# A ring of gathered rows with twelve slots, later one-hots, and table gathers split by the first self loop, in a graph network with experts

## What was changed

The ring of gathered rows grows from 8 to 12 slots in both layers; in layer one the four new slots lie in the room of four blocks of the next layer's rows, and ScalarE waits for their return before it writes those blocks. Only 24 of the 45 table gathers stay ahead of the first self loop; the other 21 are issued one per step from step 14, and VectorE waits for the tables at step 46 (it was 30). The one-hots of the gathered items come later in VectorE's program (14 steps after the event that frees their buffer, it was 2; in layer two 6 slots, it was 1, with three buffers, it was two). Events are spaced by items and no longer evenly by events, and the first lies at step 50 (it was 44). In layer two the expert dots of VectorE use four scratch rows in turn (eight before).

```diff
-TAKE_RING = 8
+TAKE_RING, TAKE_OWN = 12, 8
...
-TAKE_HOTS, HOT_LAG = 3, 10
+TAKE_HOTS, HOT_LAG, HOT_SLOTS = 3, 14, 6
...
-TAKE_FROM, TAKE_END = 44, 505
-TAKE_AT = [TAKE_FROM + i * (TAKE_END - TAKE_FROM) // len(EVENTS) for i in range(len(EVENTS))]
+TAKE_FROM, TAKE_END = 50, 505
+TAKE_AT = [TAKE_FROM + items[0] * (TAKE_END - TAKE_FROM) // len(TAKES) for items in TAKES_OF]
+TABLES_FIRST, TABLES_AT, TABLES_DONE = 24, 14, 46
...
+            before, items = TAKES_OF[events[0]][0], TAKES_OF[events[-1]][0] - TAKES_OF[events[0]][0]
             for n in events:
-                self.takes[n] = begin + (n - events[0]) * (end + 1 - begin) // len(events)
+                self.takes[n] = begin + (TAKES_OF[n][0] - before) * (end - begin) // items
...
+        lent = [*range(DENSE - TAKE_RING + TAKE_OWN + 1, DENSE), BLOCKS - 1]
+        def took(r):
+            return own_slots[:, r, :] if r < TAKE_OWN else k.rows[1][:, lent[r - TAKE_OWN], :]
+        def given_back(b):
+            r = TAKE_OWN + lent.index(b)
+            return EVENT_OF[max(i for i in range(len(TAKES)) if i % TAKE_RING == r)] + 1
...
-            for s in range(QUARTERS):
...
-            for g in range(TAKEN):
...
-            pool.wait_ge(taken_in, 16 * (QUARTERS + TAKEN))
+            def take_table(s):
...
+            for s in range(TABLES_FIRST):
+                take_table(s)
...
-                takes = iter(range(len(TAKES)))
+                takes, tables = iter(range(len(TAKES))), iter(range(TABLES_FIRST, QUARTERS + TAKEN))
...
+                    if n >= TABLES_AT:
+                        for s in itertools.islice(tables, 1):
+                            take_table(s)
...
-                    if n == TAKE_FROM - 14:
+                    if n == TABLES_DONE:
                         dve.wait_ge(taken_in, 16 * (QUARTERS + TAKEN))
                         takes()
...
-                        if n == (TAKE_FROM - 12 + 2 * h if h < TAKE_HOTS else TAKE_AT[HOT_ENDS[h - TAKE_HOTS]] + 2):
+                        if n == (TABLES_DONE + h if h < TAKE_HOTS else TAKE_AT[HOT_ENDS[h - TAKE_HOTS]] + HOT_LAG):
                             take_hots(h)
...
                         act.wait_ge(act_ready, PLACE[b] + 1)
+                        if b in lent:
+                            act.wait_ge(take_used, given_back(b))
...
-                out = junk[:, e, :] if e < EXPERTS - 2 else pre[:, e % 2, :]
+                out = (pre if e % 4 < 2 else junk)[:, e % 2, :]
+                if e >= 4:
+                    dve.wait_ge(dotted, i * (EXPERTS - 1) + e - 3)
...
-                    if slot == (0 if h < 2 else o.takes[HOT_ENDS[h - 2]] + 1):
+                    if slot == (0 if h < TAKE_HOTS else o.takes[HOT_ENDS[h - TAKE_HOTS]] + HOT_SLOTS):
                         take_hots(h)
```

More of the change, by code:

```diff
@@ L12 @@
+import itertools
 import math
@@ L347, in take_products @@
     if r < 0:
-        return k.nc.tensor.matmul(psum, tails[:, g % 2], took[:, TAKES_OF[n][0] % TAKE_RING, :], start=True, stop=False)
+        return k.nc.tensor.matmul(psum, tails[:, g % 2], took(TAKES_OF[n][0] % TAKE_RING), start=True, stop=False)
     h = HOTS.index((g, r // HOT_ROUNDS))
@@ L352, in take_products @@
         mm = k.nc.tensor.matmul(psum[q * QUARTER:(q + 1) * QUARTER], rounds[:, h % k.hots, r % HOT_ROUNDS * 4 + q, :],
-                                took[:, i % TAKE_RING, :], start=False, stop=False)
+                                took(i % TAKE_RING), start=False, stop=False)
     return mm
@@ L488, in build_layer_one @@
         brow = sb("m_b1", [P, D], fp32)
-        x_even = sb("m_x_even", [P, TAKE_RING, D], fp32)
+        x_even = sb("m_x_even", [P, TAKE_OWN, D], fp32)
         x_bufs = (x_even, x_odd)
@@ L494, in build_layer_one @@
         k.hots = TAKE_HOTS
-        took = x_even[:].bitcast(fp16)
-        spare = x_even[:].rearrange("p r d -> p (r d)").bitcast(i32)[:, TAKE_RING * D - 2 * (QUARTERS * ROUNDS + TAKEN):]
+        own_slots = x_even[:].bitcast(fp16)
+        spare = x_even[:].rearrange("p r d -> p (r d)").bitcast(i32)[:, TAKE_OWN * D - 2 * (QUARTERS * ROUNDS + TAKEN):]
         taken = spare[:, 0:2 * QUARTERS * ROUNDS].rearrange("p (s j k) -> p s j k", s=QUARTERS, k=2)
@@ L692, in _ @@
             pool.wait_ge(norm_ready, BLOCKS)
-            for s in range(QUARTERS):
-                start = bass.IndirectOffsetOnAxis(ap=take_i[:, s:s + 1], axis=0)
-                pool.indirect_dma_start(out=taken[:, s].rearrange("p j k -> p (j k)"), out_offset=None, in_=k.io["edges"],
-                                        in_offset=start).then_inc(taken_in, 16)
-            for g in range(TAKEN):
-                start = bass.IndirectOffsetOnAxis(ap=tail_i[:, g:g + 1], axis=0)
-                pool.indirect_dma_start(out=tails[:, g, :], out_offset=None, in_=k.io["edges"],
-                                        in_offset=start).then_inc(taken_in, 16)
-            pool.wait_ge(taken_in, 16 * (QUARTERS + TAKEN))
+            def take_table(s):
+                if s < QUARTERS:
+                    start = bass.IndirectOffsetOnAxis(ap=take_i[:, s:s + 1], axis=0)
+                    out = taken[:, s].rearrange("p j k -> p (j k)")
+                else:
+                    start = bass.IndirectOffsetOnAxis(ap=tail_i[:, s - QUARTERS:s - QUARTERS + 1], axis=0)
+                    out = tails[:, s - QUARTERS, :]
+                pool.indirect_dma_start(out=out, out_offset=None, in_=k.io["edges"], in_offset=start).then_inc(taken_in, 16)
+            for s in range(TABLES_FIRST):
+                take_table(s)
             def loop(b):
@@ L712, in take @@
                     pool.wait_ge(take_used, EVENT_OF[i - TAKE_RING] + 1)
-                pool.indirect_dma_start(out=took[:, r, :], out_offset=None, in_=k.rows_d[0],
+                pool.indirect_dma_start(out=took(r), out_offset=None, in_=k.rows_d[0],
                                         in_offset=bass.IndirectOffsetOnAxis(ap=k.take_src[:, c:c + 1], axis=0)).then_inc(took_in[r], 16)
             def together():
-                takes = iter(range(len(TAKES)))
+                takes, tables = iter(range(len(TAKES))), iter(range(TABLES_FIRST, QUARTERS + TAKEN))
                 i = next(takes)
@@ L729, in _ @@
             pool.wait_ge(fits_ready, 1)
-            choose(k, nc.gpsimd, together)
+            choose(k, nc.gpsimd, together, lambda: pool.wait_ge(taken_in, 16 * TABLES_FIRST))
         @block.vector
@@ L1828, in layer_two @@
     pre = sb("_pre", [P, 2, D], fp32)
[L1829 to L1832, removed]
+    junk = sb("_junk", [P, 2, D], fp32)
+    took_slots = sb("_took", [P, TAKE_RING, 2 * D], fp16)
+    k.took_at = k.first_at + 3 * HB * PAIR * 4
+    take_oh = sb("_take_oh", [P, TAKE_HOTS, 4 * HOT_ROUNDS, QUARTER], fp16)
     tail_oh = sb("_tail_oh", [P, 2, P], fp16)
-    sb("_take_room", [P, D], fp16)
-    k.hots = 2
+    k.hots = TAKE_HOTS
+    took = lambda r: took_slots[:, r, :]
     k.x2_at = nc.sbuf_base
@@ L1851, in layer_two @@
     eps2 = sb("_eps2", [P, 1], fp32)
-    zero = took[:].rearrange("p r d -> p (r d)")[:, 0:2 * ROW].bitcast(fp32)
+    zero = took_slots[:].rearrange("p r d -> p (r d)")[:, 0:2 * ROW].bitcast(fp32)
     gb_rows, b1_rows = (k.w[0:n, 0, 0, h, 0:2 * P].bitcast(fp32) for h, n in enumerate((2 * EXPERTS * KF, EXPERTS * HB)))
@@ L1904, in layer_two @@
                                 "zero_out"))
-    wr_in, eps_set = sem("_wr_in"), sem("_eps_set")
+    wr_in, eps_set, dotted = sem("_wr_in"), sem("_eps_set"), sem("_dotted")
     raw_in, w_hi, w_lo, w_out, small_in, small_t, top, gap_ready, exp_done, gates_ready, gates_out = (
@@ L1984, in take @@
                 pool.wait_ge(take_used, EVENT_OF[i - TAKE_RING] + 1)
-            pool.indirect_dma_start(out=took[:, r, :], out_offset=None, in_=k.rows_d[1],
+            pool.indirect_dma_start(out=took(r), out_offset=None, in_=k.rows_d[1],
                                     in_offset=bass.IndirectOffsetOnAxis(ap=k.take_src[:, c:c + 1], axis=0)).then_inc(took_in[r], 16)
@@ L2284, in take_hots @@
         def take_hots(h):
-            if h >= 2:
-                dve.wait_ge(take_used, HOT_ENDS[h - 2] + 1)
+            if h >= TAKE_HOTS:
+                dve.wait_ge(take_used, HOT_ENDS[h - TAKE_HOTS] + 1)
             take_one_hots(k, take_oh, tail_oh, h).then_inc(take_hot, 1)
@@ L2309, in logits @@
             for e in experts:
-                out = junk[:, e, :] if e < EXPERTS - 2 else pre[:, e % 2, :]
+                out = (pre if e % 4 < 2 else junk)[:, e % 2, :]
+                if e >= 4:
+                    dve.wait_ge(dotted, i * (EXPERTS - 1) + e - 3)
                 dot = nc.vector.scalar_tensor_tensor(out, xn[:, i % 2, :], 1.0, wr[:, e, :], ALU.mult, ALU.mult,
                                                      accum_out=k.logits[:, o.blocks[i], e:e + 1])
+                if e < EXPERTS - 1:
+                    dot.then_inc(dotted, 1)
             if experts[-1] == EXPERTS - 1:
```

## What the kernel has to compute

```python
def _gcn_conv(x, W, b, src, dst, n):        # src_sl, dst_sl: the edges and one loop per node
    h = x @ W
    ...
    norm = dinv[src_sl] * dinv[dst_sl]
    msgs = h[src_sl] * norm[:, None]
    out = jax.ops.segment_sum(msgs, dst_sl, num_segments=n)
    return out + b
...
x = x + _L0_gnn_ref(_layernorm(x, axis=-1), edge_index, W1, b1, W2, b2)   # two convolutions, relu after each
x = x + _L0_ffn_ref(_layernorm(x, axis=-1)[None], ...)[0]                 # top 2 of 8 experts
```

## Where the time went without the edit

| what | value |
|---|---|
| median of 3 runs | 1956.93 us (1954.76 to 1959.31) |
| profiled execution | 1958.84 us, span 1956.2 us |
| TensorE busy | 1787.1 us, 91% |
| VectorE, GpSimd, ScalarE busy | 66%, 62%, 38% |
| mean granted clock of TensorE | 0.972 |

### Profiler output for the unedited kernel

The page is one execution under the profiler, slowest core; times in us unless marked ns, Lnnn a source line. Parts: engine busy times, 40 slices in busy tenths (PEclk is TensorE's granted clock), DMA queues, the critical chain, the costliest instruction groups (busy, mean ns, idle before and its releaser), DMA issues.

```text
span 1956.2 us, 40257 instructions
## 1 busy us (share of the span) xinstructions
PE 1787.1 (91%) x13381; PEld 1145.8 (59%) x13382; DVE 1293.8 (66%) x3343; ACT 736.6 (38%) x1718; POOL 1205.8 (62%) x1227
## 2 busy tenths in 40 slices
PE   6649999999999998898989988899999999999996
PEld 4535555555555553344434434446988898989885
DVE  7956676667676753356656658657987767666663
ACT  6634444544444540111111111214455444444442
POOL 5567787777877724566666765542665566656542
PEclk9879999999999999899999999999999999999998
DMA  8435555555556548779888777775233233332321
GB/s 288 149 101 210 188 199 188 188 178 191 205 189 213 186 175 290 250 266 316 284 273 276 259 239 233 245 247 208 47 53 51 43 51 52 52 49 50 50 40 19
DMA packets 129573, 332.16 MB, mean 170 GB/s; under 512 B 21488, under 2 KB 82224, under 8 KB 121984
## 3 DMA queue, kind: packets, MB, share of 16 engines
q1 hardware_dynamic: 48768, 172.73, 24.9%
q0 software_dynamic: 54880, 119.23, 23.9%
q10 hardware_dynamic: 25760, 38.02, 5.6%
HBM read 217.37 MB, written 112.53 MB: 169 GB/s over the span
## 4 chain that ended last, share of the span: by engine, by line
PE 44%; DVE 6%; DMA 5%; POOL 4%; issue 2%; ACT 1%; DVEq 0%; ACTq 0%; POOLq 0%
PE rp_bank L2854 13%; PE rp_bank L2835 12%; PE rp_bank L2089 12%; DMA r_took<-rows_d,take_src 4%; POOL r_took L1985 4%; PE rp_bank L2928 2%; PE rp_bank L2127 1%; DVE r_junk L2311 1%; PE rp_bank L2943 1%; PE rp_bank L2819 1%; PE rp_bank L352 1%; PE rp_bank L2117 1%; DVE r_pre L2311 0%; DMA r_raw<-in_L_ffn_W_dram 0%; DVE r_pre L2477 0%
## 5 line engine op out<-in xcount | busy, mean ns | idle before, releaser
L1085 PE MATMUL mp_o<-rows,m_counts 128*128 128x512 f16 x1960 | 489.4, 381 | 35.9 <-POOL m_counts L706 22.3
L713 POOL DMA_INDIRECT m_x_even<-rows_d,take_src x327 | 405.9, 1241 | 132.6 <-issue 83.2
L1985 POOL DMA_INDIRECT r_took<-rows_d,take_src x327 | 341.6, 1045 | 208.1 <-PE rp_bank L352 109.6
L2089 PE MATMUL rp_bank<-rows,adj_ring 128*128 128x512 f16 x1960 | 463.7, 390 | 4.9 <-PEq L198 4.9
L1203 ACT ACTIVATE m_counts<-mp 128x490 f16<-128x490 f32 (+4 forms) x544 | 291.6, 558 | 334.2 <-PE mp L1114 327.4
L2089 PEld LDWEIGHTS rp_bank<-rows,adj_ring 128*128 128x128 f16 x1960 | 191.6, 100 | 232.3 <-issue 35.7
L1085 PEld LDWEIGHTS mp_o<-rows,m_counts 128*128 128x128 f16 x1960 | 169.2, 97 | 196.7 <-issue 28.0
L2835 PE MATMUL rp_bank<-f_xt,w 128*128 128x256 f16 x2304 | 259.4, 273 | 1.1 <-ACT f_h L3010 1.0
L2854 PE MATMUL rp_bank<-w,f_hh 128*128 x2304 | 259.8, 273 | 0.1
L2835 PEld LDWEIGHTS rp_bank<-f_xt,w 128*128 x2304 | 225.2, 98 | 27.2 <-issue 1.6
L2854 PEld LDWEIGHTS rp_bank<-w,f_hh 128*128 128x128 f16 x2304 | 223.2, 98 | 27.9 <-issue 0.6
(11 more groups left out here) (361 smaller groups left out, 1883.8 us busy)
## 6 DMA issues: line engine op xcount, KB each, us to landing
adj<-m_counts SPq DMA_DIRECT2D x40, 1568.0 KB, 5.8
adj_ring<-adj SPq DMA_DIRECT2D x40, 800.0 KB, 5.4
adj_ring<-adj SPq DMA_DIRECT2D x40, 768.0 KB, 5.4
r_raw<-in_L_ffn_W_dram ACTq DMA_DIRECT2D x16, 1024.0 KB, 10.1
w_parts<-r_parts ACTq DMA_DIRECT2D x8, 1024.0 KB, 5.4
w<-w_parts SPq DMA_DIRECT2D x8, 1024.0 KB
rows<-in_x_turned_dram SPq DMA_DIRECT2D x7, 896.0 KB, 6.9
rows_d<-rows SPq DMA_DIRECT2D x7, 896.0 KB, 5.7
```

What stands on the lines that cost most here:

```text
L713: pool.indirect_dma_start(out=took[:, r, :], out_offset=None, in_=k.rows_d[0], in_offset=bass.IndirectOffsetOnAxis(ap=k.take_src[:, c:c + ...
L1085: mm = nc.tensor.matmul(ps_o[q], counts[:, q, s, :], k.rows[0][:, s, :], start=i == 0, stop=i == BLOCKS - 1)
L1985: pool.indirect_dma_start(out=took[:, r, :], out_offset=None, in_=k.rows_d[1], in_offset=bass.IndirectOffsetOnAxis(ap=k.take_src[:, c:c + ...
L2089: mm = nc.tensor.matmul(ps_o[b % 2], adj[:, m % ADJ_RING, at:at + P], rows[:, s, :], start=s == 0, stop=s == BLOCKS - 1)
```

## Measured

The kernel now needs 3.9% less time.

The changed kernel takes 1881.07 us (median, 1878.12 to 1884.42), against 1957.39 us before: ratio 0.961, 95% interval 0.959 to 0.964, about 76 us less. The profiled spans differ by 80.0 us (1956.2 and 1876.2).

What follows compares the result with a forecast made beforehand. The prediction took TensorE to set the pace outside the expert stage. It summed 23 us from the first layer and 43 us from the second to 66 us off 1956.93, near 1892 us, range 1864 to 1926.

Steps and rivals of the forecast that it cites:

- The sum: Whole kernel: 23 us from the first layer and 43 us from the second, 66 us off 1956.93, near 1892 us.
- Layer two, the rows: Second layer: twelve slots give a third event, about 6 us more; 26 of 30.5 us of TensorE's row waits come back.
- Layer two, the clock: Second layer: a clock of 0.96 over 605 us costs about 24 us; 13 us come back if shorter stalls raise it.
- Layer two, VectorE's sums: Second layer: TensorE's 20.5 us of waits for VectorE's sums fall by 4 us, as one-hots no longer stop VectorE.
- Layer one, the total: First layer: net gain about 23 us, from 22.3 us of wait plus 8 us earlier start less 7 us charged back.
- the 22.3 us wait for the first self loop: First layer: with 24 gathers ahead, the self loop runs near 106 us, not 136.05, and TensorE's whole wait goes.
- late tables at the first gathered item: First layer: tables land near 138 us, VectorE reads them from step 46, four steps ahead of TensorE; about 7 us charged.
- Layer one, the gathered rows: First layer: TensorE's 9.3 us of waits for gathered rows mostly go with twelve slots.
- Layer one, the one-hots: First layer: the prediction has no term for the later one-hots, neither gain nor cost.
- The experts: Expert stage: no gain or loss is counted there in the sum of 66 us.
- the split of VectorE's expert dots: Second layer: splitting the expert dots adds waits on VectorE only, off the path.

## Review

### Why the prediction was right on the time, and which of its steps were not

The main cause of the measured outcome is layer two, 57.0 of the 80.0 us between the profiles (601.55 to 544.6 us). There two parts of the change act side by side: the deeper ring of gathered rows, which is the larger, and the new spacing of the events. With the ring of gathered rows alone put back to eight slots, layer two took 578.8 us, 34.2 us more, and TensorE again waited 33.6 us for rows where the changed kernel waits 3.4. With the even spacing of the events alone put back, it took 567.6 us, 23.0 us more, and TensorE waited 23.3 us for VectorE's sums, not 7.0. The two losses add up to 57.2 us, as much as the whole gain of that layer; no run put both back at once.

- **The sum.** Forecast were 66 us off, with 1892 us (66 off 1956.93 is 1891); measured were 76 us off, with 1881 us, inside the range of 1864 to 1926.
- **Layer two, the rows: right.** The forecast took 26 of 30.5 us of waits for gathered rows back through a third event of lead; 27.1 us came back. GpSimd can now refill a slot further ahead: in layer two it waited 48.0 us for TensorE to give a slot back, where it had waited 109.6, and 95.2 us with the ring alone put back to eight. The gathers did not land faster (median time from issue to landing 4.6 us before, 5.1 us after).
- **Layer two, the clock: right, a little small.** The forecast counted 13 us for a higher clock from shorter stalls; TensorE's products take 17.5 us less, at a granted clock of 0.99 where it was 0.96. The changed kernel shows what one stall can cost: after 3.40 us of waiting ten products took 4.45 us at a clock of 0.50, and 2.32 us a little later at 1.00. The Trainium skill's page "TensorE: Matmul & The Clock Gate", in "Wait — 56ns, not 53.3ns?", gives 426.7 ns from start to start of a 512-column product at the lower clock and 215.7 ns at the higher; the trace agrees, with about 0.44 and 0.23 us for each of the ten, the last one's tail included.
- **Layer two, VectorE's sums: the step that failed.** The forecast said that the waits for VectorE's sums fall only a little, by 4 us, "as the one-hots no longer stop VectorE". They fell by 13.5 us, from 20.5 to 7.0, and not for that reason: with the one-hots alone at their old place layer two stayed at 543.8 us with 7.0 us of such waits. The larger part is in which slot (a step of layer two's common list) a gathered block, one of the nine whose rows GpSimd gathers, ends. With even spacing seven of the nine ended one slot behind a dense block, and in the wait looked at VectorE had two activations and two sets of eight expert dots, 11 us, ahead of its next sum. Moving only the last of each block's ten events later, with all others spaced evenly, cut the waits from 23.3 to 9.8 us and layer two from 567.6 to 554.1 us. The spacing by items moves that end as a by-product, and the forecast did not price the spacing at all. The last 9.5 us of its 23.0 us are not explained by a run.
- **Layer one, the total: right in part by luck, by terms that were off.** Forecast 23 us, measured 23.5 us. The forecast let the 22.3 us wait for the first self loop go whole and charged 7 us for late tables at the first gathered item, after a first row gather that took 6.20 us; in the changed kernel that gather took 0.94 us. In fact 11.5 us of wait came back at the third self loop, which stands in GpSimd's program behind the first fill of the ring, and that fill waits for VectorE's indices. With all table gathers put back ahead of the first self loop, TensorE waited 26.4 us for self loops, so the split is worth 14.9 us of waits. Of these 26.4 us, 7.5 stood at the third self loop, although no table was late: VectorE now makes the indices at step 46, behind the fill's step 38, and the forecast did not set the two side by side. The remaining 4 us of the 11.5 match the 3.93 us that VectorE waited for the last table; no run moved VectorE's step alone. With the fill moved behind the third self loop, that wait vanished and 6.3 us of others came, 3.5 for rows and 2.8 for one-hots, so that layer one gained 5.3 us.
- **Layer one, the gathered rows: gone, but the slots were not needed for it.** The forecast had the 9.3 us of waits for gathered rows go mostly through twelve slots. They went whole; but with the ring alone put back to eight slots they were 1.0 us. Which other part removed them no run shows.
- **Layer one, the one-hots: not priced.** The forecast gave their later place no gain there. With the old place alone, layer one was 15.3 us longer, of which 8.5 us came ahead of the third self loop, where one table gather took 8.47 us, as one did with the ring alone put back, and in no other profile. Some 7 us remain: VectorE, which waited 154.4 us in layer one for TensorE to free the buffers of the gathered items' one-hots, made those of the adjacency late, and TensorE waited 6.1 us for them in three pieces. In the kernel before, TensorE's waits for the adjacency's one-hots were only 0.9 us in this part, so its trace showed little of this cost.
- **The experts: right.** The forecast saw no change there; the last stage took 611.3 and 611.8 us. It also held that the split of VectorE's expert dots, in layer two, costs TensorE nothing; no run put that back alone, so it is not shown.

The two late waits, for VectorE's sums and for the third self loop, are of one kind: an instruction that TensorE waited for stood in its engine's program behind other work. The Trainium skill's page "PSUM — Partial Sum Buffer", in "Engine vs sequencer instructions", calls the queues of ScalarE, VectorE and GpSimd strictly first in, first out; the traces agree, with the third self loop at 156.81 us behind a fill that began at 140.08 us.

### What to carry to other kernels

Before pricing a later or earlier place of some work, list what stands behind it in that engine's program, and ask which of it another engine waits for: the late sums and the third self loop were such neighbours. Where two streams of blocks end on one grid of slots, look at the distance between their ends; a shift of nine events by one or two slots was worth 13.5 us. The parts of such a change can be read from one run each if the stages follow one another: put one back, and compare the stage and not only the total. Then look inside the stage for a single odd instruction: one gather of 8.47 us was more than half of what the old place of the one-hots seemed to cost.

### What the runs showed of the hardware

The gathers' median time from issue to landing in layer two grew from 4.6 to 5.1 us (4.7 us with the ring alone put back to eight slots), while layer two's DMA share rose from 0.79 to 0.85 and its rate from 265 to 293 GB/s. The adjacency's loads show no such trend: those of 800 KB took 6.4 us where they took 5.1, those of 768 KB 5.1 us where they took 5.4. TensorE waited for no adjacency load in either trace, at a share of 0.85 too.

Most gathers of 128 rows kept GpSimd busy for about 0.95 us, but a single one in layer one took 6.20 us in the profile before, and 8.47 us in two of the changed profiles (the ring back at eight; the one-hots at their old place); what sets it off is not shown.
